# Two groups per rectifying instruction, and rounded parts from GpSimd for two of three groups

### What is the reference?

```python
def _L3_gnn_ref(features, A, W1, b1, g1, be1, W2, b2, g2, be2):
    ...
    agg = jnp.einsum('nm,bmd->bnd', A_hat, features)
    x = agg.reshape(-1, d)
    h = jax.nn.relu(_batchnorm(x @ W1.T + b1, g1, be1))   # 256 hidden features
    out = h @ W2.T + b2                                   # 128 features
    out = _batchnorm(out, g2, be2)
    return out.reshape(b, n, -1)
x = _layernorm(x + _L3_gnn_ref(...), axis=-1)
```

### Which lines change?

ScalarE rectifies the AGG chunk first and the X3 chunk second; groups 0 and 1 alone, from group 2 on two groups in one instruction of 1,024 columns. The tile relu has six slots instead of four. For the 20 groups from 2 on whose number isn't a multiple of three, GpSimd makes two rounded parts of the AGG chunk: hi is a copy in the rounded type, lo is the chunk less hi. TensorE multiplies them in three passes of the rounded type (hi by hi, weight's lo by hi, weight's hi by lo) in place of one product in f32. The parts lie where the LSTM's input weights were; the weight's own two parts lie where its last recurrent weight was, and are made by ScalarE and VectorE ahead of the stage. The loops of ScalarE and TensorE are written out.

```diff
+RELUS = 6
+WHOLE = 2
+RELU_RUNS = [(g, 1) for g in range(WHOLE)] + [(g, 2) for g in range(WHOLE, 32, 2)]
+PARTED = [g for g in range(WHOLE, 32) if g % 3]
...
-            relu = sb("relu", [128, RING, 2, COLS], fp32, features_only)
+            relu = sb("relu", [128, RELUS, 2, COLS], fp32, features_only)
...
+        w2T_parts = whh[:, :, SKIPS - 2, 0:D]
...
+        def relu_count(g, k):
+
+            run = max(i for i, (first, _) in enumerate(RELU_RUNS) if first <= g)
+            return 2 * run + (1 if k else 2)
+
+        def relu_parts(g):
+
+            return [wih[:, d, PARTED.index(g) % RING, :] for d in (HI, LO)]
...
             for i in range(parts):
-                sp.wait_ge(relu_ready, 2 * (i + 1) * q)
+                sp.wait_ge(relu_ready, relu_count((i + 1) * q - 1, 0))
                 load_back(x3_dram, i, x3_back)
...
+            for i, g in enumerate(PARTED):
+                hi, lo = relu_parts(g)
+                pool.wait_ge(relu_ready, relu_count(g, 1))
+                if i >= RING:
+                    pool.wait_ge(out_filled, PARTED[i - RING] + 1)
+                pool.tensor_copy(hi, relu[:, g % RELUS, 1, :]).then_inc(relu_hi, 1)
+                pool.wait_ge(relu_hi, i + 1)
+                pool.tensor_tensor(lo, relu[:, g % RELUS, 1, :], hi.bitcast(fp32), ALU.subtract).then_inc(relu_lo, 1)
...
             def features(g, r):
 
-                wait(pe, out_kept, late(g, g - RING + 1))
-                for k in range(2):
-                    pe.wait_ge(relu_ready, g * 2 + k + 1)
-                    i = mm(F[:, r, :], w2T_l3[:, k, :], relu[:, r, k, :], start=(k == 0), stop=(k == 1))
+                if g >= RING:
+                    pe.wait_ge(out_kept, g - RING + 1)
+                pe.wait_ge(relu_ready, relu_count(g, 0))
+                i = mm(F[:, r, :], w2T_l3[:, 0, :], relu[:, g % RELUS, 0, :], start=True, stop=False)
+                if g not in PARTED:
+                    pe.wait_ge(relu_ready, relu_count(g, 1))
+                    i = mm(F[:, r, :], w2T_l3[:, 1, :], relu[:, g % RELUS, 1, :], start=False, stop=True)
+                else:
+                    parts = relu_parts(g)
+                    pe.wait_ge(relu_hi, PARTED.index(g) + 1)
+                    for a, d in PASSES:
+                        if d == LO:
+                            pe.wait_ge(relu_lo, PARTED.index(g) + 1)
+                        i = mm(F[:, r, :], w2T_parts[:, a, :], parts[d], start=False, stop=(a, d) == PASSES[-1])
                 i.then_inc(out_filled, 1)
 
-            ring(pe, features)
+            pe.wait_ge(split_lo, len(SPLITS) + 1)
+            for g in range(GROUPS):
+                features(g, g % RING)
...
+            act.activation(w2T_parts[:, HI, :], w2T_l3[:, 1, :], ACT.Copy).then_inc(split_hi, 1)
             act.wait_ge(bn_dve, 6)
...
-            def relu_group(g, r):
-
-                wait(act, out_filled, late(g, g - RING + 1))
-                if isinstance(g, int) and g == PEEL - 1:
+            def relu_run(g, count):
+
+                if g + count > RELUS:
+                    act.wait_ge(out_filled, g + count - RELUS)
+                if g == EARLY_PARTS * GROUPS // 8:
                     act.wait_ge(hpre_late, 16 * (8 - EARLY_PARTS))
-                for k, src in enumerate((X3, AGG)):
-                    act.activation(relu[:, r, k, :], src[:, g, :], ACT.Relu, bias=bn[:, 6 + k:7 + k],
+                r = g % RELUS
+                for k, src in ((1, AGG), (0, X3)):
+                    act.activation(relu[:, r:r + count, k, :], src[:, g:g + count, :], ACT.Relu, bias=bn[:, 6 + k:7 + k],
                                    scale=bn[:, 8 + k:9 + k]).then_inc(relu_ready, 1)
 
             act.wait_ge(hpre_early, 16 * EARLY_PARTS)
-            ring(act, relu_group)
+            for g, count in RELU_RUNS:
+                relu_run(g, count)
...
             bn_chain(V.tensor_scalar(bn[:, 2:4], mv[:, :, 1], EPS, None, ALU.add))
+            dve.wait_ge(split_hi, len(SPLITS) + 1)
+            V.tensor_tensor(w2T_parts[:, LO, :], w2T_l3[:, 1, :], w2T_parts[:, HI, :].bitcast(fp32), ALU.subtract)\
+                .then_inc(split_lo, 1)
             dve.wait_ge(bn_pool, 1)
```

More of the change, by code:

```diff
@@ L345, in build_adj_resnorm_d4 @@
         relu_ready = sem("relu_ready")
+        relu_hi, relu_lo = sem("relu_hi_ready"), sem("relu_lo_ready")
         out_filled = sem("out_filled")
```

### Where does the old version spend its time?

One profiled execution on the slowest core, in us unless ns is written; L12 is line 12 of the kernel. 1 busy time (PEld: TensorE's weight loads), 2 busy tenths in 40 slices (PEclk: granted clock), 3 DMA queues, 4 the chain that ended last, 5 costly groups with the idle time before them and its releaser, 6 DMA issues.

```text
span 1421.7 us, 25202 instructions
## 1 busy us (share of the span) xinstructions
PE 1354.3 (95%) x8676; PEld 1195.2 (84%) x8676; DVE 1195.9 (84%) x3631; ACT 933.7 (66%) x1973; POOL 287.8 (20%) x427
## 2 busy tenths in 40 slices
PE   8899999999999999999999999999999999867976
PEld 7789898989898989999898989898989988754443
DVE  3668889888989888888988888988888888886777
ACT  4456676676757666666667675756666666755858
POOL 0111211212121212111121212121211112210057
PEclk9899999999999999999999999999999999988999
DMA  3000000101000000001010100000000100045424
GB/s 114 16 8 9 16 31 2 45 1 38 8 31 16 31 16 16 31 9 38 2 44 1 38 9 31 15 31 16 16 31 9 38 1 16 16 154 201 148 99 169
DMA packets 29887, 55.42 MB, mean 39 GB/s; under 512 B 3394, under 2 KB 4676, under 8 KB 29636
## 3 DMA queue, kind: packets, MB, share of 16 engines
q1 hardware_dynamic: 29764, 53.84, 10.8%
HBM read 28.66 MB, written 25.17 MB: 38 GB/s over the span
## 4 chain that ended last, share of the span: by engine, by line
PE 81%; DVE 12%; ACT 4%; POOL 2%; issue 1%; SPq 0%; DMA 0%; ACTq 0%; DVEq 0%; POOLq 0%
PE G L829 30%; PE F L723 12%; PE F L734 7%; PE F L907 4%; PE F L820 3%; PE F L711 2%; PE F L702 2%; PE F L813 2%; PE F L692 2%; PE F L752 2%; PE F L746 2%; PE F L758 2%; PE F L807 2%; PE F L790 2%; PE F L766 1%; PE F L740 1%
## 5 line engine op out<-in xcount | busy, mean ns | idle before, releaser
L987 ACT ACTIVATE G<-G,gbias 128x512 f32<-128x512 f32 (+2 forms) x448 | 239.9, 539 | 118.8 <-PE G L829 118.0
L829 PE MATMUL G<-XW,wih 128*128 128x256 f32 (+2 forms) x1584 | 293.0, 323 | 5.7 <-DVE XW L1296 3.3
L829 PEld LDWEIGHTS G<-XW,wih 128*128 128x128 f32 x1584 | 240.1, 190 | 25.3 <-DVE XW L1296 4.9
L829 PE MATMUL G<-hs,whh 128*128 128x256 f32 (+2 forms) x1152 | 207.0, 315 | 0.3 <-DVE hs L1301 0.2
L589 POOL TENSOR_TENSOR XW<-H,XW 128x256 fp32r<-128x256 f32 (+1 forms) x112 | 103.3, 941 | 470.7 <-ACT XW L995 469.0
L723 PE MATMUL F<-y2T,w 128*128 128x512 f32 x768 | 191.2, 398 | 7.0 <-DVE y2T L1171 7.0
L829 PEld LDWEIGHTS G<-hs,whh 128*128 128x128 f32 x1152 | 171.7, 189 | 8.2 <-DVE hs L1306 0.5
L723 PEld LDWEIGHTS F<-y2T,w 128*128 128x128 f32 x768 | 140.1, 188 | 40.0 <-issue 10.1
L1000 ACT ACTIVATE tanhc<-cell 128x512 f32<-128x512 f32 (+2 forms) x176 | 89.9, 511 | 52.1 <-DVE cell L1270 28.4
L734 PE MATMUL F<-w,h2T 128*128 128x128 f32 x1024 | 119.5, 275 | 0.0
L734 PEld LDWEIGHTS F<-w,h2T 128*128 128x128 f32 x1024 | 118.1, 192 | 1.2
(11 more groups left out here) (195 smaller groups left out, 2807.9 us busy)
## 6 DMA issues: line engine op xcount, KB each, us to landing
xin<-in_x SPq DMA_DIRECT2D x32, 256.0 KB, 2.6
x_dram<-x SPq DMA_DIRECT2D x32, 256.0 KB, 2.0
hpre_dram<-E SPq DMA_DIRECT2D x32, 256.0 KB, 2.0
X<-hpre_dram SPq DMA_DIRECT2D x8, 1024.0 KB, 9.4
X<-x_dram SPq DMA_DIRECT2D x8, 1024.0 KB, 5.6
out_rows<-fin SPq DMA_DIRECT2D x32, 256.0 KB, 2.0
AGG<-in_l_wihT SPq DMA_DIRECT2D x1, 1024.0 KB, 7.1
AGG<-in_l_whhT SPq DMA_DIRECT2D x1, 768.0 KB, 7.7
```

Of the source, the lines that this page charges most:

```text
L829: i = mm(o, weights[:, a, g * D:(g + 1) * D], data[d], start=first and (a, d) == PASSES[0], stop=last and (a, d) == PASSES[-1], skip_group ...
L987: act.activation(gact[:, 0:width] if g == GATE_G else G[:, g, 0:width], G[:, g, 0:width], ACT.Tanh, bias=gbias[:, p - 1, g:g + 1], scale=1 ...
```

### How long did it take before?

| | before |
|---|---|
| median of three runs | 1421.4 us (1420.81 to 1422.79) |
| time of the profiled execution | 1423.57 us |
| its span on the core | 1421.7 us |
| granted TensorE clock, mean | 0.982 |
| TensorE busy | 1354.3 us (95%) |
| VectorE busy | 1195.9 us (84%) |
| ScalarE busy | 933.7 us (66%) |
| GpSimd busy | 287.8 us (20%) |

### Faster or slower?

The kernel needs nearly the same time, 0.14% less.

| | before | after |
|---|---|---|
| median of 22 runs each | 1420.76 us (1418.73 to 1423.17) | 1418.63 us (1416.35 to 1420.60) |
| ratio of the runs, 95% interval | | 0.9986 (0.9980 to 0.9991) |
| span of the profiled execution | 1421.7 us | 1416.6 us |
| TensorE busy in it | 1354.3 us | 1347.2 us |
| GpSimd busy in it | 287.8 us | 325.5 us |

The kernel became faster by 0.14%, 2.0 us, with an interval of 1.3 to 2.8 us. The two profiled spans differ by 5.1 us, more than the medians do, and not all of that is the change.

A forecast was written before the change was run, and what follows sets the result against it. The prediction took TensorE to bound the features stage, with GpSimd just keeping up. Saving 3.4 us on 20 parted groups and losing 0.7 us at the first product gave -2.7 us, from 1421.4 to 1418.7 us, range 1416.6 to 1422.4 us.

The forecast's parts named there:

- TensorE sets the pace: Features stage: TensorE runs 57.8 us without a gap from 1297.64, and ScalarE and VectorE wait for it.
- A parted group saves 0.17 us, twenty save 3.4 us: TensorE, features stage: three rounded passes take 0.69 us against 0.86 us for an f32 product, all on the chain.
- The first product starts 0.7 us later, and that is lost: Start of features stage: first product needs both rectified chunks of group 0, so starts about 1298.3 instead of 1297.64.
- GpSimd needs 2.3 us for a parted group and just keeps up: Features stage: copy 0.61 us, subtraction 1.5 us, some handover; 4.6 us in three groups against TensorE's 4.8 us.
- The handover: GpSimd's parted groups in the features stage: some 0.15 us each, beside the copy and the subtraction.
- The risk named beforehand: Features stage: subtraction takes 2.1 us, a parted group 2.9 us; GpSimd sets the pace, kernel ends at about 1425 us.
- ScalarE keeps up: Features stage: ScalarE needs under 2.9 us for two groups against TensorE's 3.2 us; six slots let it run ahead.
- The split of the weight fits into VectorE's wait for GpSimd: Making the weight's two parts fits into time VectorE spends waiting for GpSimd, with no term in the sum.
- The sum, -2.7 us, and the chances: Whole kernel: -3.4 + 0.7 us; faster by over 0.2% 0.45, within 0.2% 0.38, slower by over 0.2% 0.17.

### Why was the prediction right, with two terms that were off?

The main cause of the gain: GpSimd's rounded parts shorten TensorE's work, which sets the pace of the features stage, by 0.162 us for each of 20 groups, 3.24 us in all (from the first features product to the second aggregation, less half of the time that the products ran at the lower clock). With those parts alone, ScalarE left as it was, the kernel took 1419.15 us against 1422.87 us (ratio 0.9976, 0.9967 to 0.9985). With ScalarE's part of the change alone it took 1422.47 us (ratio 1.0000, 0.9991 to 1.0009). The forecast was 1418.7 us, and 1418.63 us was measured. It came that near with some luck: the kernel before had 1421.4 us in the three runs that the forecast started from and 1420.76 us in the 22 that were compared, so a gain of 2.7 us was forecast and one of 2.1 us measured between the medians.

- **TensorE sets the pace.** Right. Before and after it was busy without a gap from its first features product on, and its one wait there is the one ahead of that product.
- **A parted group saves 0.17 us, twenty save 3.4 us.** Right in the mechanism; 0.162 us and 3.24 us were measured. An f32 product takes 0.86 us, three rounded passes 0.69 us. With parts for 10 groups the stage, with the time at the lower clock taken out, lay halfway, within 0.03 us. The Trainium skill, "FP8 and Floating Point Precision", section "TensorE Precision Notes", states that true FP32 takes four passes through the array. The trace agrees: one f32 product takes two instructions of 0.43 us, each a little under the time of two rounded passes of 0.23 us.
- **The first product starts 0.7 us later, and that is lost.** This is the step whose size was off. The product started 0.79 us later, but in the traces only about half of that was lost, because the prediction had the later start cost its full length and left out that the clock was about to rise anyway. The rise doesn't follow the first product: in the traces of eight executions, of this kernel and its variants, it came 10.3 to 11.6 us after the last product of the fused stage, and 3.1 to 5.2 us after the first features product. A later start so leaves less of the work at the lower level. With chunk 0 rectified first again for groups 0 and 1, the product started 0.71 us earlier; that lengthened its time at the lower level by 0.70 us and shortened the stage by 0.36 us.
- **GpSimd needs 2.3 us for a parted group and just keeps up.** Right in the outcome, and the term was too high. The subtraction takes 1.29 us, not the 1.5 us that came from scaling 0.99 us for 336 columns by the number of columns. Part of that time doesn't grow with the columns: in the trace of before a subtraction of 256 columns took 0.74 us, and with 1.29 us for 512 columns that makes an estimate of 0.19 us for the fixed part. It explains about half of the 0.2 us; the rest stays open. The handover, put at 0.15 us, was 0.03 us (1.93 - 0.61 - 1.29). A parted group so costs GpSimd 1.93 us where it has work waiting, which is 3.9 us in three groups against TensorE's 4.8 us, and between 1301 and 1350 us GpSimd was busy for 35.83 of 49.00 us, which is 73% and not nearly full. The risk named beforehand, 2.1 us for a subtraction, didn't appear in any of 20. The Trainium skill, "GPSIMD Engine Reference", section "3.1 Elementwise — side-by-side cycle accounting", gives about 2.6 cycles an element for a two-input operation. At the 1.2 GHz of the section's example that is an estimate of 1.11 us for 512 columns plus the cost of starting one, which fits the 1.29 us. With parts for all 30 groups the margin was gone: TensorE waited for the subtraction group after group, and the kernel took 1425.84 us against 1422.87 us.
- **ScalarE keeps up.** Right, and it would have without the pairs: with one group at a time and four slots TensorE never waited for it after the first product.
- **The split of the weight fits into VectorE's wait for GpSimd.** Right to within 0.04 us: from the first batch norm's aggregation to the first rectifying instruction it was 3.96 us before (1292.81 to 1296.77 us) and 4.00 us after (1291.16 to 1295.16 us).
- **The sum, -2.7 us, and the chances.** By the terms as measured it is 0.79 - 0.40 - 3.24 = -2.85 us, where 0.40 is half of the 0.79 us. The pair of traces shows -3.02 us, since after the change the products had 0.35 us less at the lower clock than the later start alone explains (5.24 - 0.79 = 4.45 us, and 4.10 us measured), and half of that is gained. The runs show -2.0 us (-2.8 to -1.3), so the sum lies at the edge of their interval or just outside. Where the missing 0.9 us went isn't known. The last stage doesn't show it: in the two profiled executions it took 64.8 us before and 64.3 us after, a gain and no loss. In eight traces the features stage began anywhere from 1294.98 to 1297.57 us, and how far the runs differ there isn't on record. The chance of 0.45 on a gain of over 0.2% (2.8 us) stood badly beside a forecast of 2.7 us: the outcome, 0.14%, lay within 0.2%.

What stays open is whether the later start costs more in whole runs than in the stage. The two kernels with parts for 20 groups whose first product waits for one rectified chunk alone came out at ratios of 0.9976 and 0.9973 to the kernel before, the change itself at 0.9986 and, taken once more, 0.9984, but not on the same chips, and the intervals overlap.

### What carries over to other kernels?

Where TensorE sets the pace with f32 products and another engine idles, three rounded passes over parts made by that engine can pay: here they saved a fifth of a product (0.86 to 0.69 us). Count the idle engine's time for one piece against TensorE's time between pieces, and part only as many as it can feed: with 20 of 32 groups this stage gained 3.0 us (60.1 to 57.1 us), with 30 of 32 it lost 3.9 us (64.0 us). A change that should bring 0.2% is read from the stage with the clock taken out, because runs of this kernel lie up to 4 us apart.

### What did the runs show of the hardware that wasn't expected?

**How long the clock stayed at the lower level didn't depend on when the next products came.** TensorE idles between its last product of the fused stage and the first features product, for 6.4 us before the change and 7.2 us after it. In all eight traces the granted clock fell 3.5 to 4.8 us after that last product and stayed at the lower level for 6.82 to 6.83 us, whether that gap was 6.4 us, as in the trace of before, or 7.2 us. The Trainium skill, "TensorE: Matmul & The Clock Gate", section "What's actually happening", states that the number of products at the lower level differs between runs of one kernel. The traces agree, by the time instead of the number: 4.10 us and 4.42 us of lower clock after the first product in two executions of the changed kernel.

**It happens again between the features stage and the last one, with a size that went with the kernel.** Windows of 4 us from the second aggregation on, first of the changed kernel, then of the one without parts (the column before the DMA share is the granted clock):

```profile
1352.27:1356.27 4.00, 0.10 (x1) 0.13 (x2) 1.97 (x7) 1.08 (x2) 1.57 (x3) 0.91 0.00 0
1356.27:1360.27 4.00, 4.00 (x14) 2.33 (x15) 1.17 (x8) 0.44 (x1) 1.27 (x2) 0.67 0.00 0
1360.27:1364.27 4.00, 4.00 (x22) 2.42 (x21) 3.90 (x31) 0.88 (x2) 2.31 (x5) 1.00 0.03 6
```

```profile
1354.95:1358.95 4.00, 0.09 (x1) 0.12 (x2) 1.97 (x7) 1.08 (x2) 1.56 (x3) 0.87 0.00 0
1358.95:1362.95 4.00, 4.00 (x11) 2.55 (x12) 1.16 (x8) 0.44 (x1) 1.28 (x2) 0.50 0.00 0
1362.95:1366.95 4.00, 4.00 (x14) 2.13 (x13) 2.55 (x18) 0.81 (x1) 1.17 (x3) 0.78 0.01 2
```

The clock is back at 1.00 in the third window of the first, and only within the third window of the second. By that column it was at the lower level for 3.4 us in the first and 6.8 us in the second. It was 3.4 us in all four traces with 20 parted groups and 6.8 us in the other four, that of before among them. GpSimd's first power of the last stage, on which the first finished rows depend, started 9.97 us after the aggregation in the first (1362.24 us) and 11.19 us after it in the second (1366.14 us), though both kernels run the same instructions there; in the trace of before it was 10.34 us. The stretch from the aggregation to the end of the span was 64.3 to 64.6 us in the four traces with 20 parted groups and 64.8 to 65.6 us in the other four. So the shorter features stage may bring the kernel some tenths of a microsecond here as well; that the one causes the other isn't shown.

**A rectifying instruction of 1,024 columns took 1.22 us, one of 512 columns 0.80 us.** Back to back two of the short ones take 1.41 us (1302.42 to 1303.13 us is one step of 0.71 us in the trace of before), a long one 1.13 us (1299.13 to 1300.26 us in that of after). ScalarE so saves 0.28 us for each pair of chunks, which this stage had no use for.
